# A graph kernel's edge gathers: SyncE fetches some of the rows that GpSimd's gathers fetched

**Trace summary.** One profiled execution on the slowest core, in us unless ns is written; L12 is line 12 of the kernel. 1 busy time (PEld: TensorE's weight loads), 2 busy tenths in 40 slices (PEclk: granted clock), 3 DMA queues, 4 the chain that ended last, 5 costly groups with the idle time before them and its releaser, 6 DMA issues. The chain is left out here.

```text
span 16708.0 us, 72365 instructions
## 1 busy us (share of the span) xinstructions
PE 5236.3 (31%) x6238; PEld 1539.2 (9%) x6238; DVE 9736.0 (58%) x11755; ACT 2188.4 (13%) x4747; POOL 12578.5 (75%) x13328
## 2 busy tenths in 40 slices
PE   2333333332233333333223333333322333333332
PEld 1000000000000000000000000000000111111110
DVE  6666666666466666666646666666664444444445
ACT  2111111111011111111101111111111111111110
POOL 7777777777777777777777777777777777777777
PEclk9999999999999999999999999999995666666665
DMA  2211112121111111111111111111112222222222
GB/s 77 57 54 55 57 55 58 55 58 48 20 29 29 29 29 29 29 29 28 28 21 29 29 28 29 29 29 29 29 34 71 79 79 79 79 79 79 79 78 58
DMA packets 639803, 794.38 MB, mean 48 GB/s; under 512 B 252774, under 2 KB 418460, under 8 KB 627084
## 3 DMA queue, kind: packets, MB, share of 16 engines
q0 software_dynamic: 426768, 272.89, 10.1%
q1 hardware_dynamic: 99804, 295.38, 5.0%
q10 hardware_dynamic: 113184, 225.69, 3.7%
HBM read 442.63 MB, written 350.37 MB: 47 GB/s over the span
## 5 line engine op out<-in xcount | busy, mean ns | idle before, releaser
L589 POOL DMA_INDIRECT g<-table,idx x9375 | 8846.1, 944 | 2860.2 <-issue 2856.4
L692 PE MATMUL bank<-ad,ad_sel 4*128 4x512 f32 (+1 forms) x2352 | 2211.4, 1088 | 5305.8 <-DVE adf L1265 5305.8
L589 POOL DMA_INDIRECT g<-tablex,idx x3125 | 2948.7, 944 | 952.4 <-issue 952.4
L1255 DVE STREAM_TRANSPOSE h_sb<-g 128x512 f32<-128x512 f32 (+1 forms) x588 | 607.0, 1032 | 4000.5 <-DMA g<-table,idx 4000.5
L735 PE MATMUL bank<-d_b,w_out 128*128 128x512 f32 (+1 forms) x784 | 728.8, 1085 | 2458.3 <-ACT d_b L936 2458.3
L676 PE MATMUL bank<-r_in,qsel 4*128 4x512 bf16 (+2 forms) x784 | 444.5, 567 | 2877.2 <-issue 1841.6
L1352 DVE STREAM_TRANSPOSE bank<-g 128x512 f32<-128x512 f32 x196 | 142.1, 725 | 1940.2 <-DMA g<-tablex,idx 1940.2
L701 PE MATMUL bank<-h_sb,w_as 128*128 128x512 f32 x1176 | 1216.7, 1138 | 137.6 <-DVE h_sb L1255 137.6
L692 PEld LDWEIGHTS bank<-ad,ad_sel 4*128 4x128 f32 x2352 | 676.1, 316 | 6219.7 <-DVE adf L1265 5602.6
L754 ACT ACTIVATE idx<-idx_all 128x16 int32 (+1 forms) x784 | 168.7, 216 | 6147.1 <-DVE h_sb L1255 3871.3
L1265 DVE TENSOR_TENSOR_SCAN adf<-r_sb,adf,bank 128x512 f32<-128x512 f32 (+1 forms) x588 | 711.1, 1209 | 113.9 <-PE bank L692 113.9
(11 more groups left out here) (225 smaller groups left out, 7135.5 us busy)
## 6 DMA issues: line engine op xcount, KB each, us to landing
state<-o_sb ACTq DMA_DIRECT2D x582, 288.0 KB, 2.1
g<-table,idx POOLq DMA_INDIRECT x9375, 2.4
auxx<-wide SPq DMA_DIRECT2D x97, 1056.0 KB, 4.2
xd_in<-auxx SPq DMA_DIRECT2D x194, 512.0 KB
xe_t<-in_edge_attr SPq DMA_DIRECT2D x196, 256.0 KB
g<-tablex,idx POOLq DMA_INDIRECT x3125, 2.5
vmax<-o_sb ACTq DMA_DIRECT2D x194, 256.0 KB, 2.1
r_in<-rrow SPq DMA_DIRECT2D x776, 4.0 KB
```

What stands on the lines that cost most here:

```text
L589: eng.indirect_dma_start(o, None, t[:, :], bass.IndirectOffsetOnAxis(ap=idx[k][:, j:j + 1], axis=0)).then_inc(e_g[k][j // (W // 2)], 16)
L692: last = eng.matmul(p_ad[:, 0:c], ad_sel[:, h, :], view(ad[b], h, [[2, c]], parts=NQ), start=(h == 0), stop=(h == 1))
L1255: v_.transpose(view(h_sb[b], 0, [[1, w], [w, SQ]]), view(g[k], 0, [[F, w], [1, F]])).then_inc(E["tin"], 1)
```

**Timings so far.**

| | us |
|---|---|
| median of 3 runs (16712.04 to 16713.22) | 16713.18 |
| profiled execution's own time | 16709.81 |
| its span in the trace | 16708.0 |
| GpSimd (POOL) busy | 12578.5 (75%) |
| VectorE (DVE) busy | 9736.0 (58%) |
| TensorE (PE) busy | 5236.3 (31%) |
| ScalarE (ACT) busy | 2188.4 (13%) |

**Task.**

```python
h = (x @ W.T).reshape(n, heads, ch)
logits = leaky_relu(a_s[src] + a_d[dst], slope)
ex = exp(logits - segment_max(logits, dst)[dst])
alpha = ex / (segment_sum(ex, dst)[dst] + 1e-16)
out = segment_sum(alpha[:, :, None] * h[src], dst) + bias
...
e_feat = concatenate([x[rol], x[col], edge_attr], axis=-1)
v = relu(e_feat @ W1 + b1) @ W2 + b2
x = layernorm(x + maximum(segment_max(v, col), x))
```

**Patch.** SyncE gets a row buffer for 128 rows (two in turn) and a register. In each pass it fetches, after the loads of a chunk, eight rows: for each it loads an id from the ids in SBUF to the register and issues a transfer of one row of the table at that address. After 16 chunks the 128 rows are there, and one transfer puts them into the last column of buffer g number 2, for the first chunk of that buffer in the next 16. GpSimd leaves that column out: 11 of the columns in each pass. VectorE's waits on the gathers count 16 less for each, and it waits for the column's transfer as well. The loops of GpSimd and VectorE have bodies of 16 chunks in place of 4 after the first 16 chunks, and SyncE's bodies have 32 in place of 2 (4 in the MLP).

```diff
+SPAN = 16
+AHEAD = 2
+NG = (NF - AHEAD - 1) // SPAN
+PER = P // SPAN
+assert NI - 1 == NG + 1 << 2 and SPAN % NB == 0 and AHEAD < NB
...
+        row_g = [sb(f"row_g{b}", [P, HID]) for b in range(2)]
...
+        r_g = [sem(f"r_g{k}") for k in range(4)]
...
+            def fetch(pass_, d, t):
+
+                tab, w = (table, F) if pass_ < 3 else (tablex, HID)
+                b, t = t // SPAN, t % SPAN
+                span = d * 2 + b
+                n = pass_ * NC + AHEAD
+                if t == 0 and (type(span) is not int or 0 < span <= NG):
+                    eng.wait_ge(r_g[pass_], span * (P * 16))
+                    need(eng, S["aidx"], span * SPAN + (n + 1))
+                    tick(eng, "tickl")
+                    o = g[AHEAD][:, W // 2 - 1, F:2 * F] if pass_ < 3 else gx[AHEAD][:, W - 1, :]
+                    eng.dma_start(o, row_g[1 - b][:, 0:w]).then_inc(S["col"], 16)
+                if type(span) is int and span >= NG:
+                    return
+                if t == 0:
+                    need(eng, S["aidx"], span * SPAN + (n - SPAN + NB + 1) if type(span) is not int or span > 1 else 0)
+                    tick(eng, "tickl")
+                for p in range(t * PER, (t + 1) * PER):
+                    at = span * SPAN + (SPAN + AHEAD)
+                    eng.reg_load(src_row, idx_all[p:p + 1, at, W - 1:W] if type(at) is int else idx_all[p:p + 1, bass.ds(at, 1), W - 1:W].rearrange("p c k -> p (c k)"))
+                    eng.dma_start(row_g[b][p:p + 1, 0:w], tab[bass.ds(eng.snap(src_row), 1), :]).then_inc(r_g[pass_], 16)
+
+            def in_turn(step):
+
+                n = (NC - AHEAD) // (2 * SPAN)
+
+                def spans(d):
+                    for t in range(2 * SPAN):
+                        step(d * (2 * SPAN) + (AHEAD + t), t, d)
+                spans(0)
+                with eng.Fori(1, n - 1) as d:
+                    spans(d)
+                spans(n - 1)
+                for t in range(NC - AHEAD - n * 2 * SPAN):
+                    step(n * 2 * SPAN + AHEAD + t, t, n)
...
+                def step(v, t, d):
+                    load_gat(layer, v, t % 2)
+                    fetch(layer, d, t)
+                    if t % 2:
+                        fill_x(d * SPAN + t // 2)
+
+                in_turn(step)
+                if layer == 0:
+                    fill_x(NC // 2 - 1)
...
+            def step_mlp(v, t, d):
+                load_mlp(v, t % 2)
+                fetch(3, d, t)
+
+            in_turn(step_mlp)
...
             def gather_pass(pass_):
-                with eng.Fori(1 if pass_ == 0 else 0, NI - 1) as i:
+                with eng.Fori(1 if pass_ == 0 else 0, SPAN // NB) as i:
                     for k in range(NB):
                         gather_edges(pass_, i * NB + (pass_ * NC + k), k)
+                with eng.Fori(1, NG + 1) as i:
+                    for k in range(SPAN):
+                        gather_edges(pass_, i * SPAN + (pass_ * NC + k), k % NB, W - 1 if k == AHEAD else W)
                 for k in range(NB):
                     gather_edges(pass_, NC - NB + (pass_ * NC + k), k, cols(NI - 1, k) // SQ)
 
...
+        def fetched(i):
+
+            return min(i * NB // SPAN, NG)
+
+        def takes_column(i):
+            return i * NB % SPAN == 0 and 0 < i * NB <= NG * SPAN
+
+        def gathered(pass_, i, k, h, f=0, j=0):
+
+            if k == AHEAD and h:
+                if type(f) is not int:
+                    return f * (SPAN // NB * (W // 2 * 16) - 16) + gathered(pass_, j, k, h)
+                return gathered(pass_, i, k, None) + (-16) * ((fetched(i) if type(i) is int else f) + pass_ * NG)
+            h = 1 if h is None else h
...
-                def turn(i, k):
+                def turn(i, k, f=0, j=0):
                     b = k % 2
                     for h in range(2):
-                        eng.wait_ge(e_g[k][h], gathered(layer, i, k, h))
+                        eng.wait_ge(e_g[k][h], gathered(layer, i, k, h, f, j))
+                    if k == AHEAD and (takes_column(i) if type(i) is int else type(f) is not int and j == 0):
+                        eng.wait_ge(S["col"], ((fetched(i) if type(i) is int else f) + layer * NG) * 16)
                     c, w = cols(i, k), cols(i, k) // SQ
                     v_.transpose(view(h_sb[b], 0, [[1, w], [w, SQ]]), view(g[k], 0, [[F, w], [1, F]])).then_inc(E["tin"], 1)
...
-                with eng.Fori(1, NI - 1) as i:
+                with eng.Fori(1, SPAN // NB) as i:
                     for k in range(NB):
                         chunk(i, k)
+                with eng.Fori(1, NG + 1) as d:
+                    for j in range(SPAN // NB):
+                        for k in range(NB):
+                            chunk(d * (SPAN // NB) + j, k, d, j)
...
```

More of the change, by code:

```diff
@@ L236, in build @@
             "xload", "x_t", "par0", "wrep", "wnode", "tickp", "samples", "sums", "ticks", "tickt", "aidx",
-            "l1", "rowi", "bound", "cntv", "sel", "acc", "start", "wpe", "ticks2", "tickl")}
+            "l1", "rowi", "bound", "cntv", "sel", "acc", "start", "wpe", "ticks2", "tickl", "col")}
         q_row = [sem(f"q_row{k}") for k in range(KT)]
@@ L381, in load_gat @@
                 load_r(v, b, E[f"ld{b}"])
+            src_row = eng.alloc_register("src_row")
             head = [eng.value_load(dstp.rearrange("(a b) -> a b", b=1)[LEAD + q * Q:LEAD + q * Q + 1, :], min_val=0, max_val=NP - 1) for q in range(NQ)]
@@ L435, in _ @@
                     eng.wait_ge(S["rw"], 1 + 16 * (8 + len(pieces)))
+                    eng.wait_ge(S["src"], 32)
                 load_gat(layer, 0, 0)
                 load_gat(layer, 1, 1)
-                def steps(v, b):
-                    if not isinstance(v, int) or v + 2 < NC:
-                        load_gat(layer, v + 2, b)
                 def fill_x(i):
@@ L472, in _ @@
             load_mlp(1, 1)
-            load_mlp(2, 0)
-            load_mlp(3, 1)
-            with eng.Fori(1, NI - 1) as i:
[L476 to L479, removed]
+            def step_mlp(v, t, d):
+                load_mlp(v, t % 2)
+                fetch(3, d, t)
+            in_turn(step_mlp)
             node(4)
@@ L609, in _ @@
             node(4)
-        def gathered(pass_, i, k, h):
+        def fetched(i):
[8 more added lines that the diff above has]
+            h = 1 if h is None else h
             last = min(W // 2, max(0, cols(NI - 1, k) // SQ - h * (W // 2))) * 16
@@ L1248, in _, with lead @@
                 slope = 0.01 if layer == 0 else 0.2
-                def turn(i, k):
+                def turn(i, k, f=0, j=0):
                     b = k % 2
                     for h in range(2):
-                        eng.wait_ge(e_g[k][h], gathered(layer, i, k, h))
+                        eng.wait_ge(e_g[k][h], gathered(layer, i, k, h, f, j))
+                    if k == AHEAD and (takes_column(i) if type(i) is int else type(f) is not int and j == 0):
+                        eng.wait_ge(S["col"], ((fetched(i) if type(i) is int else f) + layer * NG) * 16)
                     c, w = cols(i, k), cols(i, k) // SQ
                     v_.transpose(view(h_sb[b], 0, [[1, w], [w, SQ]]), view(g[k], 0, [[F, w], [1, F]])).then_inc(E["tin"], 1)
-                def lead(i, k):
+                def lead(i, k, f=0, j=0):
                     b, c, e = k % 2, cols(i, k), before(i, k)
@@ L1260, in lead @@
                     if layer or type(i) is not int or i * NB + k > 1:
-                        turn(i, k)
+                        turn(i, k, f, j)
                     need(eng, E["rs"], n + 1)
@@ L1302, in sums, with chunk @@
                     v_.transpose(view(o_sb[b], 0, [[OW, w], [1, SQ]]), view(s_b[b], 0, [[1, w], [w, SQ]])).then_inc(E["ts"], 1)
-                def chunk(i, k):
+                def chunk(i, k, f=0, j=0):
                     logits(i, k)
-                    lead(i if k + 1 < NB else i + 1, (k + 1) % NB)
+                    lead(i if k + 1 < NB else i + 1, (k + 1) % NB, f, j)
                     sums(i, k)
@@ L1342, in rows, with mlp @@
                     v_.tensor_tensor(pre[h][:, 0:c], xds[b][h][:, 0:c], p_hid[h][:, 0:c], ALU.add).then_inc(M["pre"], 1)
-            def mlp(i, k, more=True):
+            def mlp(i, k, f=0, j=0, more=True):
                 v, b = i * NB + k, k % 2
@@ L1347, in mlp @@
                 for h in range(2):
-                    eng.wait_ge(e_g[k][h], gathered(3, i, k, h))
+                    eng.wait_ge(e_g[k][h], gathered(3, i, k, h, f, j))
+                if k == AHEAD and (takes_column(i) if type(i) is int else type(f) is not int and j == 0):
+                    eng.wait_ge(S["col"], ((fetched(i) if type(i) is int else f) + 3 * NG) * 16)
                 for h in range(2):
@@ L1367, in _ @@
                 mlp(0, k)
-            with eng.Fori(1, NI - 1) as i:
+            with eng.Fori(1, SPAN // NB) as i:
                 for k in range(NB):
                     mlp(i, k)
```

(4 more changed lines are left out.)

**Predicted.** GpSimd's edge gathers, 1.248 us each, were taken to bound the four passes; leaving out 44 of them saves 55 us of 16,713 us, with SyncE's added work off the path: 16,660 us expected, range 16,648 to 16,790.

**After the run.** Change in run time: -0.33%.

The changed kernel takes 16658.18 us (median of 10 runs, 16655.46 to 16659.15), the kernel before 16712.67 us (16710.44 to 16714.35): 54.5 us less, a ratio of 0.9967 with a 95% interval of 0.9958 to 0.9977. The prediction was 16,660 us.

The account below looks back on a forecast made before the run.

Parts of the forecast that it names:

- The bound: In the four passes, GpSimd's edge gathers set the time: 12,500 at 1.248 us make 15,607 of the 16,713 us.
- The sum: Whole kernel: 44 gathers fewer on the path that sets the end, 55 us less, from 16,713 to 16,660 us.
- its single term: GpSimd in the four passes: 11 columns fewer in each, 44 gathers x 1.248 = 55 us saved.
- SyncE's price: SyncE's added work each chunk: eight rows take some 13 us, and SyncE is back before the next chunk.
- The strongest way to be slower: SyncE at 2.6 us a row needs 21.5 us a chunk, delaying 704 chunks: some 17,790 us; slower in all 0.29.
- The rival of the loop turns: GpSimd's longer loop body stalls 2.4 us at each of 44 turns, giving back 106 us: about 16,764 us; slower in all 0.29.

**Why the prediction was right.**

**The bound was right.** It said that GpSimd's edge gathers bound the four passes at 1.248 us each, 0.944 us busy and 0.305 us of issue, with no other wait of any size between them. After the change 12,456 gathers at 1.2486 us account for the kernel as 12,500 did. VectorE still stands waiting for gathers, 3965.7 us in the layers.

**The sum was right, and so was its single term.** The main cause of the 54.5 us is that GpSimd issues 44 indirect gathers fewer, each on the path that sets the end: 44 x 1.248 = 55 us. With the new loops alone the kernel took 16712.4 us, against 16713.4 us of before; with SyncE fetching its rows as well, but GpSimd still gathering every column, 16714.4 us; only when the 44 gathers were left out did it come to 16658.2 us. With 92 gathers left out, a column every 8 chunks, it took 16600.2 us, 113.2 us less. So the gain goes by the count of gathers, at 1.23 to 1.24 us each.

**SyncE's price was mis-sized, on the harmless side.** The prediction put a row at 1.6 us (0.80 us for a transfer addressed by a register, and as much again for loading the id) and eight rows at some 13 us. A row took 1.03 us: 0.439 us for the load of the id, 0.258 us for the issue, the rest register work and time between them. Eight rows and the chunk's loads took 8.9 us of 19.9 us, and SyncE still waited 11.1 us a chunk. The 0.80 us were read from four transfers in a row, as the sum of issue and address work, and their issue alone was dearer than a row's (kernel before; ns: least/median/most):

```profile
L429 SPq DMA_DIRECT2D aux<-adtable x12: 569/606/682, 244.7 to 8499.8; - x12
```

So a transfer between other places, 0.606 us to issue against 0.258 us, was taken as the price of a row's; why the two differ is not shown. Nothing of this reached the time, because SyncE was off the path either way.

**The strongest way to be slower exists, and was not reached.** The prediction said that SyncE would hold up the loads if its chunk grew past GpSimd's 19.97 us. With 24 rows a chunk instead of 8 SyncE's chunk was 25.7 us in the median and the kernel took 20618 us, with GpSimd waiting 4089 us for ids. The changed kernel stood at less than half of that limit.

**The rival of the loop turns did not show, and where it can be seen its condition was not met.** The prediction allowed for a stall of 2.4 us at each of 44 turns of GpSimd's longer loop, for fetching code that is no longer held; that would have given back 106 us. The longest gap of GpSimd's issue before an edge gather is 0.3 us, as before, and the loops alone cost nothing. More code is fetched, 3.55 MB in place of 0.34 MB, but in the second layer it is not GpSimd's: between 5000 and 8000 us the instruction queue brought 3 packets with the new loops alone, while GpSimd turned its loop 9 times, and 58 packets once SyncE fetched its rows. The Trainium skill ("Runtime: NRT & Kernel Launch", Instruction fetch mechanics) says that a taken branch to code that is no longer held has to fetch it before execution goes on. No run here shows that stall at GpSimd's loop. What it would cost there stays open, since nothing shows that the loop's code was ever fetched anew.

**What to carry to other kernels.**

When one engine issues equal pieces of work back to back and waits for nothing, the gain from moving pieces away is their count times their full pitch, gap included, here 1.248 us and not the 0.944 us of busy time; and it holds as long as the engine that takes them over keeps its whole round shorter than the bound engine's. Look at the waits of that engine first: 18.5 us of idle time a chunk was room for 8 rows of 1.03 us and for 16, but not for 24. And check in the trace that an added cost was really run, by its count, before reading anything from an unchanged time: four loads of each id in the source ran as one, 5,632 in all, and the time stayed at 16660 us.

**What the runs showed of the hardware.**

- Loading one id from SBUF to a register of SyncE took 0.439 us (median of 5,632, at most 1.394 us). The Trainium skill ("Runtime: NRT & Kernel Launch", Instruction fetch mechanics) gives about 200 ns a register for TENSOR_LOAD, even in bulk. Here, one id at a time from SBUF, it was more than twice that, and the measurement decides.
- Issuing a transfer addressed by a register took SyncE 0.258 us for a row of the table into SBUF and 0.606 us for a row of adtable into aux (medians).
- One row of 128 bytes fetched through a register took 1.03 us of SyncE; one gather of 128 rows took 1.248 us of GpSimd. Row by row SyncE is some hundred times dearer; it paid only because its time was free.
- The granted TensorE clock that the trace records differed between executions that took the same time. It differs between the two profiled executions, too: in the same stretch of the third layer it was 1.00 (2.4 GHz) before and 0.50 (1.2 GHz) after. The rows of that stretch (PE busy and count, granted clock, DMA share, GB/s), before and after:

```profile
8500.00:12000.00 3500.00, 1116.23 (x1230) 1.00 0.13 29
```

```profile
8500.00:12000.00 3500.00, 1119.40 (x1232) 0.50 0.14 29
```

The matmul that spreads the target terms took 1091 ns before and 1092 ns after in it. The ends of matmuls are modelled in this profile, but their starts agree too: from the first of a chunk's four such matmuls to the start of the next group it was 3.71 us before (from 8599.76 us) and 3.70 us after (from 8611.16 us). Among the runs of the changed kernel the mean granted clock was 0.53 in some and 0.90 in others, with 16655 to 16659 us at either. By the page's slices the clock stood at the lower level from the first slice of that execution on, with TensorE two to three tenths busy as in the execution before; the recorded level made no difference to the time. Whether TensorE really ran at the lower level stays open.
